# Context attention over nine gathered keys per query, in place of all 512 keys under a mask

**Profile.** One profiled execution on the slowest core, in us unless ns is written; L12 is line 12 of the kernel. 1 busy time (PEld: TensorE's weight loads), 2 busy tenths in 40 slices (PEclk: granted clock), 3 DMA queues, 4 the chain that ended last, 5 costly groups with the idle time before them and its releaser, 6 DMA issues. The chain is left out here.

```text
span 4001.1 us, 58793 instructions
## 1 busy us (share of the span) xinstructions
PE 3742.0 (94%) x18492; PEld 2882.4 (72%) x18492; DVE 2420.5 (60%) x3756; ACT 1753.0 (44%) x3026; POOL 552.1 (14%) x592
## 2 busy tenths in 40 slices
PE   7899999789999979999786999999999999999987
PEld 6566657656665746556445887888888999999986
DVE  4666643466664334544226776677777777777787
ACT  3233332323333212222214665556565666666665
POOL 0000000000000001111111333111111111112211
PEclk9999999899999989999897999999999999999998
DMA  2211103321110350000434776677777887888887
GB/s 99 84 42 42 42 27 110 108 86 42 42 42 25 112 181 21 10 21 11 146 113 157 227 227 210 217 235 243 244 231 247 250 263 247 265 266 274 276 300 251
DMA packets 193144, 603.96 MB, mean 151 GB/s; under 512 B 21344, under 2 KB 30464, under 8 KB 193056
## 3 DMA queue, kind: packets, MB, share of 16 engines
q1 hardware_dynamic: 161680, 497.84, 36.3%
q0 software_dynamic: 29264, 100.83, 10.5%
q10 hardware_dynamic: 2112, 4.19, 0.3%
HBM read 544.02 MB, written 58.87 MB: 151 GB/s over the span
## 5 line engine op out<-in xcount | busy, mean ns | idle before, releaser
L1735 PE MATMUL bank<-e_xT,e_gu_hi 128*128 128x512 f32 (+8 forms) x3696 | 769.7, 350 | 13.3 <-DVE e_xT L1621 7.3
L1735 PEld LDWEIGHTS bank<-e_xT,e_gu_hi 128*128 128x128 f32 x3696 | 614.4, 189 | 62.6 <-issue 13.1
L1614 DVE TENSOR_TENSOR e_gu_lo<-raw,e_gu_hi 128x1024 fp32r<-128x1024 f32 x468 | 563.9, 1224 | 119.2 <-ACT e_gu_hi L1672 114.4
L1672 ACT ACTIVATE e_gu_hi<-raw 128x1024 fp32r<-128x1024 f32 x468 | 485.1, 1053 | 120.9 <-DMA raw<-in_e_w 84.2
L1737 PEld LDWEIGHTS bank<-e_xT,e_gu_lo 128*128 128x128 f32 x3696 | 480.7, 191 | 14.6
L1737 PE MATMUL bank<-e_xT,e_gu_lo 128*128 128x256 f32 (+8 forms) x3696 | 485.8, 274 | 0.0
L1614 DVE TENSOR_TENSOR e_dn_lo<-raw,e_dn_hi 128x1024 fp32r<-128x1024 f32 x252 | 308.7, 1225 | 91.3 <-ACT e_dn_hi L1672 85.6
L1750 PE MATMUL bank<-e_dn_hi,e_hT 128*128 128x512 f32 x780 | 317.4, 407 | 9.0 <-POOL e_wcol L1579 8.8
L1752 PE MATMUL bank<-e_dn_hi,e_hT 128*128 128x512 f32 x780 | 309.0, 396 | 0.0
L1751 PE MATMUL bank<-e_dn_lo,e_hT 128*128 128x512 f32 x780 | 308.5, 396 | 0.0
L1672 ACT ACTIVATE e_dn_hi<-raw 128x1024 fp32r<-128x1024 f32 x252 | 265.3, 1053 | 29.9 <-DMA raw<-in_e_w 29.3
(11 more groups left out here) (311 smaller groups left out, 6494.9 us busy)
## 6 DMA issues: line engine op xcount, KB each, us to landing
raw<-in_e_w SPq DMA_DIRECT2D x720, 512.0 KB, 4.6
c_cT<-in_ctxT SPq DMA_DIRECT2D x32, 1024.0 KB, 7.0
q_hw<-in_head_w SPq DMA_DIRECT2D x32, 512.0 KB, 3.5
m_raw<-in_wo SPq DMA_DIRECT2D x64, 256.0 KB, 2.6
q_x<-in_x SPq DMA_DIRECT2D x8, 512.0 KB, 3.5
m_wv<-in_head_v SPq DMA_DIRECT2D x32, 128.0 KB, 2.0
m_x<-in_x SPq DMA_DIRECT2D x2, 2048.0 KB, 8.2
tmp_x<-m_y ACTq DMA_DIRECT2D x4, 1024.0 KB, 4.2
```

What stands on the lines that cost most here:

```text
L1614: v.tensor_tensor(w_at(j)[1][:], raw_at(j)[:], w_at(j)[0][:], ALU.subtract).then_inc(s.w_lo, 1)
L1672: act.activation(w_at(j)[0][:], raw_at(j)[:], ACT.Copy).then_inc(s.w_hi, 1)
L1735: pe.matmul(out[:, :, 0:n], w[0][:, k, :], xT[:, k, :, 0:n], start=(k == 0), stop=False)
```

**Old kernel.**

- median of 3 runs: 4002.56 us (4002.31 to 4004.02)
- profiled execution: its own time: 4002.75 us
- profiled execution: span: 4001.1 us
- mean granted clock of TensorE: 0.968
- TensorE matmul busy: 3742.0 us (94%)
- VectorE busy: 2420.5 us (60%)
- ScalarE busy: 1753.0 us (44%)
- GpSimd busy: 552.1 us (14%)
- issue to landing of one load of a row's context half (1 MB): 7.0 us

**Computes.**

```python
kv_c = kv @ W_kvc                     # 512 x 1024 @ 1024 x 256, for each batch row
q_c = q @ W_dq
k_rope = _rope(kv_c @ W_kr, lk)       # 64 wide, shared by the 16 heads
...
scores = (jnp.einsum('bhqd,bkhd->bhqk', q_nope, k_nope) + jnp.einsum('bhqr,bkr->bhqk', q_rope, k_rope)) * scale
k_ids = jnp.arange(lk)[None, None, :]
qs = seg_id[:, :, None]
good = (k_ids <= qs) & (k_ids >= qs - LOOKBACK)      # LOOKBACK = 8
scores = jnp.where(good[:, None, :, :], scores, NEG)
attn = jax.nn.softmax(scores, axis=-1)
out = jnp.einsum('bhqk,bkhd->bqhd', attn, v).reshape(b, lq, H * HD)
```

**Patch.** The latents are made with keys on the partitions (half a row, 256 keys, at a time), copied out with a rotary table beside them (384 numbers a key) and stored as rows in DRAM. The attention works in 32 units, each half a batch row: 32 queries of 16 heads, as four groups of eight queries. For each group one indirect DMA gathers 72 rows, nine keys for each of its eight queries; these are turned on TensorE, scored by all 128 (head, query) rows of the group, masked so that each query sees its own nine, and summed with their weights. A unit runs as one step with single buffers; the latents of the unit four ahead are made inside it, in two parts. In `queries` the rotary halves of the query are multiplied in one instruction and left unsummed, 128 wide, and the keys' rotary sum is written twice instead. The constants `iota` and `rope_k` go. Of the functions inside `contexts` the new ones are shown, not all that they replace.

```diff
+GQ = 8
+QG = LQ // GQ
+WIN = GQ * (LOOKBACK + 1)
+UG = 4
+UNITS = HALF_B * QG // UG
+SLOTS = 4
+HK = LK // 2
+KVR = KVC + P
+BIG = 2.0 ** 100
...
-                    v.tensor_tensor(rp[:, 0, :], ps[1][0:R, :], cst.rope_q[0:R, :], ALU.mult)
-                    v.tensor_tensor(rp[:, 1, :], ps[1][R:P, :], cst.rope_q[R:P, :], ALU.mult)\
-                        .then_inc(s.rope_free, 1)
-                    v.wait_ge(s.rope_free, h + 2)
                     v.tensor_tensor(qr[:, :, at(h), :].rearrange("p b h q -> p b (h q)"),
-                                    rp[:, 0, :].rearrange("p (b q) -> p b q", q=LQ),
-                                    rp[:, 1, :].rearrange("p (b q) -> p b q", q=LQ), ALU.add).then_inc(s.qr_done, 1)
-                    v.wait_ge(s.qr_done, h + 1)
+                                    ps[1][:].rearrange("p (b q) -> p b q", q=LQ),
+                                    cst.rope_q[:].rearrange("p (b q) -> p b q", q=LQ), ALU.mult).then_inc(s.rope_free, 1)
...
+        cT = [sb(f"cT{i}", [P, KC, HK]) for i in range(2)]
+        row = [sb(f"row{i}", [P, 2, KVR]) for i in range(2)]
+        kvg = [sb(f"kvg{i}", [WIN, UG, KVR]) for i in range(SLOTS)]
...
+        def each_step(engine, step):
+            with engine.Fori(0, UNITS // SLOTS - 1) as n:
+                for k in range(SLOTS):
+                    step(n * SLOTS + k, n * 2 + k // 2, k, True, True, True)
+            for k in range(SLOTS):
+                u = UNITS - SLOTS + k
+                step(u, u // 2, k, False, k < 2, k < 3)
+        def gathered(u, k):
+            return g_in[k % SLOTS], (u + (SLOTS - k % SLOTS)) * UG * 4
...
+                def store(w, k, again):
+                    sp.wait_ge(s.lat_taken, w + 3)
+                    if again:
+                        for m in range(2):
+                            sem, count = gathered(w - SLOTS + m - k % 2, k - k % 2 + m)
+                            sp.wait_ge(sem, count)
+                    sp.dma_start(kvr[k // 2][k % 2 * HK:(k % 2 + 1) * HK, :].rearrange("(t p) c -> p t c", p=P), row[k % 2][:])\
+                        .then_inc(kv_st[k % 2], 16)
...
+                def gather(u, b, k):
+                    for i in range(2):
+                        hold(g, kv_st[i], (b + 1) * 16, s.spare)
+                    hold(g, s.kg_lo, u + 1, s.spare)
+                    g.tensor_copy(gidx[:, k, :], idx[:, bass.ds(u * UG, UG)]).then_inc(s.col_ready, 1)
+                    hold(g, s.col_ready, u + 1, s.spare)
+                    for m in range(UG):
+                        g.indirect_dma_start(kvg[k][:, m, :], None, kvr[k // 2][:, :],
+                                             bass.IndirectOffsetOnAxis(ap=gidx[:, k, m:m + 1], axis=0)).then_inc(g_in[k], 16)
+                def prepare(u, b, k):
+                    g.tensor_tensor(gap[:], jbig[:], late[:, bass.ds(u * UG, UG)].unsqueeze(2).broadcast_to([P, UG, WIN]),
+                                    ALU.subtract).then_inc(s.gap_ready, 1)
+                    for src, hi, _ in query_parts(b, k % 2):
                         g.tensor_copy(hi, src).then_inc(s.q_hi, 1)
+                def step(u, b, k, latents, gathers, follows):
+                    if gathers:
+                        gather(u + 2, b + 1, (k + 2) % SLOTS)
+                    if follows:
+                        hold(g, s.sc_read, u * 2 + 2, s.spare)
+                        prepare(u + 1, b + k % 2, k + 1)
+                g.wait_ge(s.idx_ready, 1)
+                prepare(0, 0, 0)
+                gather(0, 0, 0)
+                gather(1, 0, 1)
+                each_step(g, step)
...
+                def split_queries(u, b, k):
+                    for n, (src, hi, lo) in enumerate(query_parts(b, k % 2)):
+                        v.wait_ge(s.q_hi, u * (CC + 1) + n + 1)
                         v.tensor_tensor(lo, src, hi, ALU.subtract).then_inc(s.q_lo, 1)
...
+                def split_turned(u):
+                    for n in range(2):
+                        v.wait_ge(s.kT_hi, u * 2 + n + 1)
+                        v.tensor_tensor(kT[:, 1, :, 2 * n:2 * n + 2, :], turned_keys(n)[:, 0:CC], kT[:, 0, :, 2 * n:2 * n + 2, :],
+                                        ALU.subtract).then_inc(s.kT_lo, 1)
+                def turned_keys(n):
+                    return ps[TURN[n]][:, 0:2 * (CC + 1) * WIN].rearrange("p (g c j) -> p c g j", g=2, j=WIN)
+                def turn_keys(u):
+                    v.wait_ge(s.kr_done, u + 1)
+                    v.wait_ge(s.tab_taken, u * 2 + 2)
+                    bank = ps[KR][:, 0:UG * WIN].rearrange("p (g j) -> p g j", j=WIN)
+                    v.tensor_tensor(rp[:, 0], bank[0:R], tabT[0:R], ALU.mult)
+                    v.tensor_tensor(rp[:, 1], bank[R:P], tabT[R:P], ALU.mult).then_inc(s.kr_free, 1)
+                    v.wait_ge(s.kr_free, u + 2)
+                    v.tensor_tensor(kr[0:R], rp[:, 0], rp[:, 1], ALU.add)
+                    v.tensor_tensor(kr[R:P], rp[:, 0], rp[:, 1], ALU.add).then_inc(s.kr_raw, 1)
+                    v.wait_ge(s.kr_hi, u + 1)
+                    v.tensor_tensor(k2[:, 1], kr[:], k2[:, 0], ALU.subtract).then_inc(s.kr_lo, 1)
+                def softmax(u):
+                    both = [ps[SC[n]][:, 0:4 * WIN].rearrange("p (g s j) -> p s g j", g=2, j=WIN) for n in range(2)]
+                    part = [sc[:, 2 * n:2 * n + 2, :] for n in range(2)]
+                    v.wait_ge(s.mask_ready, u + 1)
+                    for n in range(2):
+                        v.wait_ge(s.score_done, u * 2 + n + 1)
+                        v.scalar_tensor_tensor(part[n], both[n][:, 0], X_SCALE, mask[:, 2 * n:2 * n + 2, :], ALU.mult, ALU.add)\
+                            .then_inc(s.sc_part, 1)
+                    for n in range(2):
+                        v.wait_ge(s.sc_part, u * 2 + n + 1)
+                        v.scalar_tensor_tensor(part[n], both[n][:, 1], X_SCALE, part[n], ALU.mult, ALU.add).then_inc(s.sc_read, 1)
+                    v.wait_ge(s.sc_read, u * 2 + 2)
+                    v.tensor_reduce(mx[:], sc[:], AX.X, ALU.max).then_inc(s.rowmax, 1)
+                    v.wait_ge(s.rowmax, u + 1)
+                    v.tensor_tensor(sc[:], sc[:], mx[:].unsqueeze(2).broadcast_to([P, UG, WIN]), ALU.subtract).then_inc(s.shifted, 1)
+                    v.wait_ge(s.exp_done, u + 1)
+                    v.tensor_reduce(rs[:], sc[:], AX.X, ALU.add).then_inc(s.rowsum, 1)
+                    v.wait_ge(s.rowsum, u + 1)
+                    v.reciprocal(rs[:], rs[:]).then_inc(s.inverse, 1)
+                    v.wait_ge(s.inverse, u + 1)
+                    v.tensor_tensor(sc[:], sc[:], rs[:].unsqueeze(2).broadcast_to([P, UG, WIN]), ALU.mult).then_inc(s.prob_ready, 1)
+                def step(u, b, k, latents, gathers, follows):
+                    turn_keys(u)
+                    v.wait_ge(s.gap_ready, u + 1)
+                    v.scalar_tensor_tensor(mask[:], gap[:], 0.0, diag[:], ALU.min, ALU.add).then_inc(s.mask_ready, 1)
+                    v.wait_ge(s.kg_hi, u + 1)
+                    v.tensor_tensor(kg[1][:], kvg[k][:, :, 0:KVC], kg[0][:], ALU.subtract).then_inc(s.kg_lo, 1)
+                    softmax(u)
+                    v.wait_ge(s.pT_hi, u + 1)
+                    v.tensor_tensor(pT[1][:].rearrange("j g r -> j (g r)"), ps[PT][0:WIN, :],
+                                    pT[0][:].rearrange("j g r -> j (g r)"), ALU.subtract).then_inc(s.pT_lo, 1)
                     if follows:
...
+                        split_turned(u + 1)
+                        split_queries(u + 1, b + k % 2, k + 1)
...
+                def take_turned(u):
+                    for n in range(2):
+                        bank = ps[TURN[n]][:, 0:2 * (CC + 1) * WIN].rearrange("p (g c j) -> p c g j", g=2, j=WIN)
+                        act.wait_ge(s.kT_done, u * 2 + n + 1)
+                        act.activation(tabT[:, 2 * n:2 * n + 2, :], bank[:, CC], ACT.Copy).then_inc(s.tab_taken, 1)
+                        act.activation(kT[:, 0, :, 2 * n:2 * n + 2, :], bank[:, 0:CC], ACT.Copy).then_inc(s.kT_hi, 1)
+                def take_gathered(u, k):
+                    sem, count = gathered(u, k)
+                    act.wait_ge(sem, count)
+                    act.activation(kg[0][:], kvg[k % SLOTS][:, :, 0:KVC], ACT.Copy).then_inc(s.kg_hi, 1)
+                def step(u, b, k, latents, gathers, follows):
+                    act.wait_ge(s.kr_raw, u + 1)
+                    act.activation(k2[:, 0], kr[:], ACT.Copy).then_inc(s.kr_hi, 1)
+                    act.wait_ge(s.shifted, u + 1)
+                    act.activation(sc[:], sc[:], ACT.Exp).then_inc(s.exp_done, 1)
+                    act.wait_ge(s.turned, u + 1)
+                    act.activation(pT[0][:].rearrange("j g r -> j (g r)"), ps[PT][0:WIN, :], ACT.Copy).then_inc(s.pT_hi, 1)
+                    if follows:
+                        take_turned(u + 1)
+                    if latents:
+                        take_latents(u + 4, k % 2)
```

(202 more changed lines are left out.)

214 lines of the change are left out of this document (33 added, 181 removed).

**Effect.** Run time went down by 5.2%.

The changed kernel takes 3795.89 us (median of 4 runs, 3790.36 to 3798.18), the kernel before 4002.76 us beside it: a ratio of 0.9481, 95% interval 0.9464 to 0.9497, or 207 us less. The profiled execution is the fastest of the four, 3790.36 us. First the page of the changed kernel: span, busy times, and TensorE's granted clock in 40 slices.

What follows compares the result with a forecast made beforehand. TensorE was taken to bound the context stage: a half of 50 + 16 x 19 = 354 us against 435 saves 81, 162 in both, plus a few us in the query stage. Forecast 3837 us, between 3780 and 3915.

Steps and rivals of the forecast that it cites:

- TensorE bounds the stage before, 50 us a row: Old context stage: TensorE busy 99.22 of 100 us; eight 50 us rows and some 35 us start make 435 us.
- Seventy narrow records a unit at 0.15 us, 10.5 us: Changed units: score, weighted and key products and transposes, 70 records of 72 to 288 columns, cost TensorE 10.5 us.
- Waits of 1.4 us a unit: Changed units: single buffers let chains show, adding 1.4 us to TensorE's 17.6 us of work, giving 19 us.
- The start of a half, 50 us: Changed context stage: four half-row latents, a store, a gather and the first turn take about 50 us.
- The last four units "wait instead and save little": End of each half: four units lack latents but wait instead, so they save little; counted at 19 us each.
- The query stage, "a few us": Query stage: shorter VectorE work gives a few us more saving.
- Slower if a unit takes 25 us: Serial chain with gathers at 25 us or more a unit: halves 450 us, kernel near 4030 us; slower chance 0.06.

**Why the prediction was right, and where it was off.**

The forecast was 3837 us, 165 less than before; the kernel took 3795.89 us, 207 less. The main cause is the one that the forecast named: attention over nine gathered keys in place of 512 leaves TensorE, which set the pace of the context stage (99.22 us busy in 100), far fewer columns. The two stages fell from 428.3 us each to 332.9 and 329.3. In the kernel before, halving the columns of the score products alone took 39.6 us from each stage, and leaving out half of the weighted sum alone took 24.2 us, 61% and 55% of what the removed columns cost there; most of the rest turned into waits for VectorE and ScalarE, which were close behind. In the changed kernel latent products cover these chains, and one wait of 0.74 us is left in a unit of 16.9. That TensorE still sets the pace is shown by doing every weighted product twice: the stages grew by more than the price of the added products at full clock.

- **TensorE bounds the stage before, 50 us a row.** It held. The stage was taken as 435 us and is 428.3, so that 28 us lie outside its eight rows and not 35.
- **Seventy narrow records a unit at 0.15 us, 10.5 us.** This term was too large: the 24 weighted products take 2.7 us, 0.11 from one to the next, the 24 scores 2.8 us, the six key products 1.5 and the sixteen transposes 1.4, together 8.4 us. The price came from float32 products of 128 columns in the query stage, 0.126 us of busy time a record or 0.153 with their idle time, and this idle time was a wait for ScalarE that a unit does not have. The Trainium skill, "TensorE: Matmul & The Clock Gate", section "Back-to-back issue gap", gives about 81 ns for sustained pairs of weight load and product at 128 columns; this trace has 112 ns for the weighted products, whose operands are fp32r, and the trace decides.
- **Waits of 1.4 us a unit.** There is one of 0.74 us. The rotary chain of the keys takes about 3 us (3.3 estimated) and the softmax 4.1 us (as estimated), but the latents that cover the first run partly at half clock and last 3.2 us, not 2.7. The 0.45 us taken for each pass over 288 numbers came out (0.45 and 0.44), though 288/512 of the rows that it was said to be scaled from are 0.39 and 0.34. With 7.6 us of latents, 8.4 of narrow records and the wait a unit comes to 16.9 us (17.3 in the mean of twelve), not 19: 20 us less a half than forecast.
- **The start of a half, 50 us.** The key products of the first unit follow the first latents by 35.6 us (147.3 to 182.9). That is 14 us less. GpSimd issued the four gathers of a unit at 1.02 us each, not 1.8; in the first half TensorE waited for a gather once, 2.1 us, at the start. Behind the start gathers were hidden, as forecast.
- **The last four units "wait instead and save little".** The sign was wrong. They take 22 us against 17.3, because TensorE falls to half clock there (0.51), and the forecast had no term for the clock. The four took 89.5 us in the first half against the 76 that were counted, 13.5 more. Putting unused latent products into the waits of these units made the kernel faster, 3757.53 us, with the clock back at 0.90 and about 17 us a unit.
- **The query stage, "a few us".** The stretches with the queries became 12.4 us shorter. With the old number of VectorE instructions put back the kernel took 3806.41 us, 10.5 more, and 9.3 us of the 12.4 were gone.
- **Slower if a unit takes 25 us.** It did not come to that: the mean is 17.3 us with latents and 22.4 without them, at half clock.

For one half: 50 + 16 x 19 = 354 us was forecast, and 35.6 + 207.8 + 89.5 = 332.9 us measured in the first. So 194.4 us were saved in both halves, where 162 were forecast. Part of this closeness is luck: in the first half the start and the units with latents were taken 35 us too long, and two errors worked against that, 13.5 us for the clock in the last units and 6.7 us by which the stage before was taken too long.

The clock is the part that stays as a cost. The twelve units with latents run at a granted 0.90, where the stage before had 1.00. With every product of the weighted sum done twice it fell to 0.82 in these units, though TensorE was busy 97% of the time, and the two context stages took 148.6 us more where the added products at full clock account for 86 (768 x 0.112). In the changed kernel each fall within these units comes during or just behind the weighted products, and a wait of about 0.7 us lies just ahead of these. With the sum done twice the wait is the same, but the clock fell also at places where the last wait was 3.9 us and 35 narrow products past. So what precedes such a fall is a run of narrow products, with no idle time next to it; whether the short waits take part was not tried. The same page of the Trainium skill, section "What's actually happening", says that a gate sets the clock to 1.2 or 2.4 GHz by how busy TensorE has been of late. The rows agree on the two levels, and on the last units (0.50 with their waits, 0.90 once these were filled); with the sum done twice the profile shows TensorE busier and its clock lower. What feature of the narrow products goes with the fall was not tried.

**What to carry to other kernels.**

Cut TensorE columns where it sets the pace, but check which chains the removed products covered: the kernel before gave back only 55 to 61% of what was taken away. When a software pipeline drains, its filler work vanishes and TensorE can drop to half clock; here a unit with 7 us less work was then 4 to 5 us slower, and unused products in its waits paid off. Price narrow products from the time between their starts in a back-to-back run, at both clock levels.

**What the runs showed of the hardware that was not expected.**

Split products with a weight load each followed one another every 0.23 us with 512 columns, every 0.12 us with 256 and every 0.112 us with 128 at full clock: from 256 to 128 columns almost nothing was gained. At half clock those with 128 columns took 0.213 us. 128 extra float32 products in the last units shortened the kernel by 38 us, and 24 extra narrow ones in each unit with latents lowered the granted clock there from about 0.90 to 0.82.
